# One attention and feed-forward kernel: the first pair's weights with their own scale and memory in the opening stage, and one GpSimd subtraction per off-diagonal unit

### What does this kernel compute?

```python
x = L0_attn_x                                   # 1 x 2048 x 128
xn = _layernorm(x)
x = x + L0_attn(xn, wq, w_kv_down, w_k_up, w_v_up, wo) + L0_ffn(xn, weight, gamma, beta)
xn = _layernorm(x)
x = x + L1_attn(xn, ...) + L1_ffn(xn, ...)
# L0_attn: 16 heads of 64, latent of 64, rotary positions, causal mask
q = x @ wq.T;  latent = x @ w_kv_down.T;  k = latent @ w_k_up.T;  v = latent @ w_v_up.T
q = q * cos + rotate_half(q) * sin              # k in the same way
probs = softmax(q @ k.T / 8 + causal)           # 2048 x 2048 for each head
out = (probs @ v) @ wo.T
```

### What was edited?

The first pair's columns of `wqT` and `wkT` are loaded ahead of the rest and get a scale of their own; the other seven pairs get a second scale, taken while the first pair is rotated, and each head group its own factor for the exponential. `WQ` has memory of its own, no longer shared with the probabilities. The rounded weights keep two versions (plain and with the halves swapped) so that the 64 rows of a head lie together: one transfer stacks them where two of 32 rows did. The order of the first transfers, of the small products of wv and wo (`latent_to_model`) and of the first three units' scores changes. The raw transposed x is read from its PSUM bank, and a copy of it is dropped. Scaling of the other pairs' weights moves from GpSimd to ScalarE. For a unit off the diagonal GpSimd subtracts both key tiles in one instruction.

```diff
-STACKS = tuple(tuple((j * (HD // 2), (2 * j + slot) * (HD // 2)) for j in range(2)) for slot in range(2))
...
-MODEL_AFTER = (2, 5)
+MODEL_AFTER = (13, 15)
+REST_MAX_AFTER, REST_TURN_AFTER, REST_SPREAD_AFTER = (3, 5), 6, 7
...
-SCORES_AFTER = AHEAD * PER_SLOT - 5
+SCORES_AFTER = (12, 16, 20)
...
-        WQ = RAW[:, 0:WCOLS]
-        WKU = RAW[:, WCOLS:2 * WCOLS]
+        WKU = RAW[:, PBUF * 2 * CH - WCOLS:]
...
+        def raw_rows(w, a, b, swapped):
+
+            return w[:, a * WB:b * WB].rearrange("p (r h c) -> p r h c", h=2, c=WB // 2)\
+                [:, :, :, swapped * (HD // 2):swapped * (HD // 2) + HD]
+
+        def rounded_rows(w, a, b, swapped):
+
+            return w[:, a * 2 * P:b * 2 * P].rearrange("p (r s h c) -> p r s h c", s=2, h=2, c=HD)[:, :, swapped, :, :]
...
-            sp.dma_start(WQ[:, :], wqT).then_inc(w_in[0], 16)
+            sp.dma_start(first_block(WQ), first_block(wqT)).then_inc(w_in[0], 16)
             for half in range(2):
-                sp.dma_start(WKU[half * L:half * L + L, :], wkT).then_inc(w_in[1], 16)
+                sp.dma_start(first_block(WKU)[half * L:half * L + L, :], first_block(wkT)).then_inc(w_in[0], 16)
             for half in range(2):
                 cs = slice(half * 2 * CH, (half + 1) * 2 * CH)
                 sp.dma_start(COS[:, cs], cosT[:, cs]).then_inc(t_in[half], 16)
                 sp.dma_start(SIN[:, cs], sinT[:, cs]).then_inc(t_in[half], 16)
+            sp.dma_start(WQ[:, WB:], wqT[:, WB:]).then_inc(w_in[1], 16)
+            for half in range(2):
+                sp.dma_start(WKU[half * L:half * L + L, WB:], wkT[:, WB:]).then_inc(w_in[2], 16)
...
-                for at, of in STACKS[slot]:
-                    sp.dma_start(QS[at:at + HD // 2, slot, cs], SG[of:of + HD // 2, 0, cs]).then_inc(stacked[slot][half], 16)
-                    for low in range(2):
-                        sp.dma_start(KK[HD * low + at:HD * low + at + HD // 2, slot, cs], SG[of:of + HD // 2, 2, cs])\
-                            .then_inc(stacked[slot][half], 16)
+                rows_ = slice(HD * slot, HD * slot + HD)
+                sp.dma_start(QS[0:HD, slot, cs], SG[rows_, 0, cs]).then_inc(stacked[slot][half], 16)
+                for low in range(2):
+                    sp.dma_start(KK[HD * low:HD * low + HD, slot, cs], SG[rows_, 2, cs]).then_inc(stacked[slot][half], 16)
                 sp.wait_ge(low_ready, n)
-                for at, of in STACKS[slot]:
-                    sp.dma_start(QS[HD + at:HD + at + HD // 2, slot, cs], SG[of:of + HD // 2, 1, cs])\
-                        .then_inc(stacked[slot][half], 16)
-                for at, of in STACKS[slot]:
-                    sp.dma_start(QM[at:at + HD // 2, slot, cs], SG[of:of + HD // 2, 0, cs]).then_inc(stacked_low[slot][half], 16)
-                    sp.dma_start(KL[at:at + HD // 2, slot, cs], SG[of:of + HD // 2, 3, cs]).then_inc(stacked_low[slot][half], 16)
+                sp.dma_start(QS[HD:P, slot, cs], SG[rows_, 1, cs]).then_inc(stacked[slot][half], 16)
+                sp.dma_start(QM[0:HD, slot, cs], SG[rows_, 0, cs]).then_inc(stacked_low[slot][half], 16)
+                sp.dma_start(KL[0:HD, slot, cs], SG[rows_, 3, cs]).then_inc(stacked_low[slot][half], 16)
...
+            def first_keys(cs, ready):
+
+                for low in range(2):
+                    sp.dma_start(KK[HD * low:HD * low + HD, 0, cs], SG[0:HD, 2, cs]).then_inc(ready, 16)
...
             sp.wait_ge(high_ready, NCH)
+            sp.dma_start(QS[0:HD, 0, :], SG[0:HD, 0, :]).then_inc(first_stack, 16)
             sp.wait_ge(low_ready, NCH)
-            for at, of in STACKS[0]:
-                for low in range(2):
-                    sp.dma_start(QS[HD * low + at:HD * low + at + HD // 2, 0, :], SG[of:of + HD // 2, low, :])\
-                        .then_inc(first_stack, 16)
-            for at, of in STACKS[0]:
-                sp.dma_start(QM[at:at + HD // 2, 0, :], SG[of:of + HD // 2, 0, :]).then_inc(first_low, 16)
-            sp.wait_ge(high_ready, NCH + 2)
-            first_keys(0, first_stack)
+            sp.dma_start(QS[HD:P, 0, :], SG[0:HD, 1, :]).then_inc(first_stack, 16)
+            for c in range(2):
+                sp.wait_ge(high_ready, NCH + c + 1)
+                first_keys(slice(c * CH, (c + 1) * CH), first_quarter[c])
+            sp.dma_start(QM[0:HD, 0, :], SG[0:HD, 0, :]).then_inc(first_low, 16)
             sp.wait_ge(high_ready, 2 * NCH)
-            first_keys(1, second_half)
+            first_keys(slice(2 * CH, S), second_half)
+            mrow(0, 0)
             sp.wait_ge(low_ready, 2 * NCH)
-            for at, of in STACKS[0]:
-                sp.dma_start(KL[at:at + HD // 2, 0, :], SG[of:of + HD // 2, 3, :]).then_inc(first_low, 16)
+            sp.dma_start(KL[0:HD, 0, :], SG[0:HD, 3, :]).then_inc(first_low, 16)
             stack(0, 1, 0)
+            mrow(0, 1)
             stack(0, 1, 1)
-            mrow(0, 0)
-            mrow(0, 1)
             mrow(0, 2)
...
+            def turn_maxima(k, columns, n):
+
+                pe.wait_ge(am_ready, k + 1)
+                if k:
+                    pe.wait_ge(iv_ready, k)
+                pe.transpose(OU[0:n, 0:P], columns, mat(IDENT)).then_inc(am_turned, 1)
+
+            def spread_maxima(k, n):
+
+                pe.wait_ge(dg_ready, k + 1)
+                pe.matmul(OU[:, P:P + n], ONES[0:n, :], DG[0:n, k, 0:n], start=True, stop=True,
+                          skip_group_check=True).then_inc(am_spread, 1)
...
+                    if e == 2 and not a:
+                        pe.wait_ge(w_low, 2)
...
+                    if a == REST_TURN_AFTER:
+                        turn_maxima(1, AM[:, 6:8], 2)
+                    if a == REST_SPREAD_AFTER:
+                        spread_maxima(1, 2)
...
+                    if a in MODEL_AFTER:
+                        latent_to_model(MODEL_AFTER.index(a))
...
-                    if a in MODEL_AFTER:
-                        latent_to_model(MODEL_AFTER.index(a))
-                    if a == SCORES_AFTER:
+                    if a == SCORES_AFTER[0]:
                         pe.wait_ge(gg_copied, 2)
                         pe.wait_ge(zt_copied, NCH)
                         pe.wait_ge(lats_used, 2)
                         pe.sem_inc(unit_summed, PBUF)
-                        pe.wait_ge(first_low, 64)
+                        pe.wait_ge(first_low, 32)
                         pe.wait_ge(kl_ready, 1)
-                    if SCORES_AFTER <= a < SCORES_AFTER + LAG:
-                        g = a - SCORES_AFTER
+                    if a in SCORES_AFTER:
+                        g = SCORES_AFTER.index(a)
...
+            v.wait_ge(w_in[0], 48)
+            v.tensor_reduce(AM[:, 0:1], first_block(WQ), AX.X, ALU.max, apply_absolute_value=True)
+            v.tensor_reduce(AM[:, 2:3], first_block(WKU), AX.X, ALU.max, apply_absolute_value=True).then_inc(am_ready, 1)
             split(0)
-            v.wait_ge(w_in[0], 16)
-            v.tensor_reduce(AM[:, 0:1], WQ[:, :], AX.X, ALU.max, apply_absolute_value=True)
-            v.wait_ge(w_in[1], 32)
-            v.tensor_reduce(AM[:, 2:3], WKU[:, :], AX.X, ALU.max, apply_absolute_value=True).then_inc(am_ready, 1)
-            split(1)
-            v.wait_ge(std2_ready, 1)
-            v.reciprocal(RD2[:, :], SD[:, :]).then_inc(rd2_ready, 1)
+
+            def rest_max(k):
+
+                v.wait_ge(w_in[k + 1], 16 + 16 * k)
+                last = v.tensor_reduce(AM[:, 6 + k:7 + k], (WQ, WKU)[k][:, WB:], AX.X, ALU.max, apply_absolute_value=True)
+                if k:
+                    last.then_inc(am_ready, 1)
+
+            def rest_scales():
+
+                v.wait_ge(am_spread, 2)
+                link(v.tensor_scalar(AMG[:, 6:8], OU[:, P:P + 2], 1e-30, None, ALU.max))
+                powers_of_two(6, 8).then_inc(iv_ready, 1)
...
-                act.activation(XNT[:, c * CH:(c + 1) * CH], B4[c], ACT.Copy)
...
+            def rest_weights():
+
+                act.wait_ge(iv_ready, 2)
+                for k, raw, hi in ((1, WKU, WKH), (0, WQ, WQH)):
+                    for s in range(2):
+                        last = act.activation(rounded_rows(hi, 1, PAIRS, s), raw_rows(raw, 1, PAIRS, s), ACT.Copy,
+                                              scale=IV[:, 6 + k:7 + k])
+                    last.then_inc(w_rounded, 1)
+                for n, (k, raw) in enumerate(((1, WKU), (0, WQ))):
+                    act.wait_ge(w_rounded, n + 1)
+                    act.activation(raw[:, WB:], raw[:, WB:], ACT.Copy, scale=IV[:, 6 + k:7 + k]).then_inc(w_high, 1)
+
             for k in range(2 * NCH):
                 if k < NCH:
                     latent_high(k)
+                if k == NCH - 1:
+                    rest_weights()
...
+            def rest_low(k, done):
+
+                raw, hi, lo = ((WQ, WQH, WQL), (WKU, WKH, WKL))[k]
+                pool.wait_ge(w_high, done)
+                for s in range(2):
```

(209 more changed lines are left out.)

### What did one profiled run look like?

One profiled execution on the slowest core, in us unless ns is written; L12 is line 12 of the kernel. 1 busy time (PEld: TensorE's weight loads), 2 busy tenths in 40 slices (PEclk: granted clock), 3 DMA queues, 4 the chain that ended last, 5 costly groups with the idle time before them and its releaser, 6 DMA issues.

```text
span 807.9 us, 24693 instructions
## 1 busy us (share of the span) xinstructions
PE 761.1 (94%) x9959; PEld 503.2 (62%) x9959; DVE 660.5 (82%) x1609; ACT 492.4 (61%) x855; POOL 651.4 (81%) x713
## 2 busy tenths in 40 slices
PE   2767999999999999999999999999999999999887
PEld 1323666766676666766676667666666667676534
DVE  6876898888989899888888897889888987774684
ACT  6733666566656667565656665666656566666554
POOL 1735999889988989899978999898989999999200
PEclk9967999999999999999999999999999999999999
DMA  8341011110012011201111001301120112100224
GB/s 260 96 106 27 3 42 41 38 44 25 19 47 75 2 41 42 67 16 42 34 42 47 22 22 46 76 3 41 41 72 12 41 35 58 32 3 2 54 52 105
DMA packets 28354, 37.72 MB, mean 47 GB/s; under 512 B 8400, under 2 KB 13648, under 8 KB 28240
## 3 DMA queue, kind: packets, MB, share of 16 engines
q1 hardware_dynamic: 28240, 36.14, 17.6%
HBM read 6.69 MB, written 1.05 MB: 10 GB/s over the span
## 4 chain that ended last, share of the span: by engine, by line
PE 67%; DVE 19%; issue 5%; ACT 4%; SPq 3%; DMA 2%; ACTq 0%; DVEq 0%
PE ST L598 12%; PE ST L599 11%; PE WK L576 11%; PE OO L618 6%; PE OO L616 6%; PE OO L620 6%; DVE MP L1060 5%; DVE WK L1109 2%; DVE XN L1112 2%; DVE WK L1056 2%; DMA PR<-wkT 2%; DVE XN L1117 1%; PE ST L602 1%; PE WK L628 1%; PE WK L564 1%
## 5 line engine op out<-in xcount | busy, mean ns | idle before, releaser
L1516 POOL TENSOR_TENSOR PL<-PR 128x512 f16<-128x512 f32 (+3 forms) x640 | 565.8, 916 | 78.2 <-ACT PR L1349 75.0
L1349 ACT ACTIVATE PR<-ST,SC 128x512 f32<-128x512 f32 (+3 forms) x640 | 378.9, 621 | 208.3 <-PE ST L599 125.2
L1060 DVE TENSOR_REDUCE MP<-WK 128x1 f32<-128x512 f32 x384 | 260.0, 685 | 69.8 <-PE WK L576 68.1
L616 PE MATMUL OO<-LS,PR 128*128 128x65 f16 x2176 | 230.7, 192 | 0.5 <-POOL PL L1516 0.2
L618 PE MATMUL OO<-LS,PR 128*128 128x64 f16 x2176 | 230.3, 193 | 0.0
L620 PE MATMUL OO<-LS,PL 128*128 128x65 f16 x2176 | 229.7, 192 | 0.0
L598 PE MATMUL ST<-QS,KK 128*128 128x512 f16 (+3 forms) x640 | 222.9, 348 | 7.1 <-DMA QM<-MT 4.9
L576 PE MATMUL WK<-KK,QS 128*128 128x512 f16 (+3 forms) x640 | 223.8, 353 | 4.6 <-DMA KK<-SG 3.9
L599 PE MATMUL ST<-QM,KL 65*128 65x512 f16 (+3 forms) x640 | 224.2, 350 | 0.0
L616 PEld LDWEIGHTS OO<-LS,PR 128*128 128x128 bf16 x2176 | 201.7, 97 | 27.9 <-POOL PL L1516 0.9
L618 PEld LDWEIGHTS OO<-LS,PR 128*128 128x128 bf16 x2176 | 200.1, 97 | 23.1
(11 more groups left out here) (250 smaller groups left out, 833.8 us busy)
## 6 DMA issues: line engine op xcount, KB each, us to landing
KK<-SG SPq DMA_DIRECT2D x128, 64.0 KB, 2.0
QS<-SG SPq DMA_DIRECT2D x120, 64.0 KB, 2.0
QM<-SG SPq DMA_DIRECT2D x60, 64.0 KB, 2.0
KL<-SG SPq DMA_DIRECT2D x60, 64.0 KB, 2.0
SG<-COS SPq DMA_DIRECT2D x16, 128.0 KB, 2.3
X<-x SPq DMA_DIRECT2D x4, 256.0 KB, 3.7
COS<-cosT SPq DMA_DIRECT2D x2, 512.0 KB, 10.7
SIN<-sinT SPq DMA_DIRECT2D x2, 512.0 KB, 16.6
```

Of the source, the lines that this page charges most:

```text
L616: pe.matmul(o, PH[:, b, j, ts], LS[:, k0 + j, 0:L + 1], start=(k0 + j + t == 0), stop=False, skip_group_check=True)
L1060: v.tensor_reduce(best, WK[:, bank_of(n), 0:w], AX.X, ALU.max).then_inc(piece_done, 1)
L1349: act.activation(PR[:, g % PBUF, j, n0:CH], ST[:, scores_bank(g, j), n0:CH], ACT.Exp, scale=SC[:, 0:1]).then_inc(probs_ready, 1)
L1516: pool.tensor_tensor(PL[:, b, j, n0:CH], PR[:, b, j, n0:CH], PH[:, b, j, n0:CH], ALU.subtract)\
```

### What were the times without the change?

| | before |
|---|---|
| time, median of 3 runs | 809.5 us (809.05 to 810.01) |
| the profiled execution's own time | 809.71 us |
| its span | 807.9 us |
| mean granted TensorE clock | 0.981 of full speed |
| TensorE busy | 761.1 us (94%) |
| VectorE busy | 660.5 us (82%) |
| GpSimd busy | 651.4 us (81%) |
| ScalarE busy | 492.4 us (61%) |

### What did the forecast say?

The prediction took TensorE to bound the kernel through the loop, so an earlier loop begin is the gain. Savings of 3.5 + 2 + 6, about 11.5 us, gave 798 us, with a range of 793 to 804 us.

### What happened to the run time?

Run time stayed within half a per cent, down by 0.45%.

| | before | after |
|---|---|---|
| time, median of 5 runs each | 809.78 us (809.05 to 810.33) | 805.68 us (804.03 to 806.34) |
| the profiled execution's own time | 809.71 us | 804.16 us |
| its span | 807.9 us | 802.4 us |
| first rotation matmul of the opening stage | 22.58 us | 16.00 us |
| first maximum piece on VectorE | 46.03 us | 48.14 us |

The ratio is 0.9955, with a 95% interval from 0.9942 to 0.9968: faster by 4.1 us by the medians, about a third of the 11.5 us of the sum. The last row says where to look: the loop and what follows it take the same time as before, and the whole difference of the two profiles lies ahead of the loop.

What follows compares the result with a forecast made beforehand.

Steps and rivals of the forecast that it cites:

- the 11.5 us of the sum: Total predicted saving ahead of the loop: 3.5 us at the first maximum piece, 2 from wv/wo products, 6 from the mask row.
- That the loop is bound by TensorE, and its begin is what counts: Loop: TensorE busy 198.5 of 200 us with a fixed amount of work, so only when it begins matters.
- The first rotation some 6 us earlier: Opening stage: 192 of 1536 wkT columns suffice and scales skip two 1.75 us reductions, so rotation starts some 6 us earlier.
- That 3.5 us of it reach the first maximum piece: Opening stage: after VectorE's two reductions and more ScalarE passes, 3.5 us of gain reach the piece then at 46.03 us.
- About 2 us from taking the products of wv and wo out of the maxima: Row maxima before the loop: moving these small products away removes VectorE waits of up to 1.71 us, saving about 2 us.
- About 6 us from the mask row: First scores: half the transfers and the row ahead of the second head's remove VectorE's 6.22 us wait, saving 6 us.
- Nothing counted for GpSimd's joined instruction: Loop: GpSimd may save a little of 1046 ns per tile, but TensorE hardly ever waits there, so no gain counted.
- its late start as the strongest way to a slower kernel (13 us): Loop: start 685 ns later; 0.07 us reaching TensorE in each of 192 units loses 13 us, about 811 us; slower 0.05.
- second and third terms: Before the loop: 2 us from moving the wv and wo products, and 6 us from the mask row's wait.
- its first: Opening stage: 3.5 us of the earlier first rotation reaching the first maximum piece.

### Why the direction was right and the size was not

**The main cause of the measured 4.1 us.** The gain came from the mask row, the small transfer for which the first scores wait: it was worth about as much as the whole change. With nothing but this row put ahead of the second head's transfers, the kernel before took 803.55 us instead of 809.19 (its median over 17 runs). The early start on the first pair's weights, worth some 4 us more, was lost to six ScalarE passes over the other pairs' weights, placed ahead of the first pair's last roundings: with the passes moved behind the first pair the changed kernel took 799.19 us instead of 805.68. In the profiles the account closes: VectorE's first maximum piece (the first block of scores of which it takes the row maxima) came 2.1 us later than before, and the stretch from there to the loop became 7.7 us shorter, so the loop began 5.6 us earlier.

- **That the loop is bound by TensorE, and its begin is what counts: right.** From the loop's first rotation to the end it was 735.4 us before and 735.5 after. The profiled loop began 5.6 us earlier and the span ended 5.5 us earlier.
- **The first rotation some 6 us earlier: right.** It moved from 22.58 to 16.00 us, when 192 columns of each weight replaced 1536 ahead of it.
- **That 3.5 us of it reach the first maximum piece: wrong, and this is the step that failed.** The piece came at 48.14 us, 2.1 us later than before, so 5.6 us of the sum are missing here. The prediction named VectorE's two reductions, which took 1.55 us each as estimated, and "more passes" of ScalarE, which it did not lay out in time. They are six passes, 6.4 us in all, from 33.4 to 39.8 us. Behind them in ScalarE's program stood the rounding of the fourth query chunk, then a feed-forward copy, for which TensorE stood still 3.68 us, and behind TensorE VectorE, for 5.05 us with one chunk left to rotate. With the passes later, and nothing else changed but GpSimd's steps on their results, the first piece came at 42.10 us: 3.9 us ahead of before, where 3.5 had been expected. So the gain was there, and the order of ScalarE's program spent it. Of the 6.0 us between 48.14 and 42.10 some 3.7 are TensorE's later resumption and 2.5 its slower work after the pause, at a lower granted clock (the rows are in the section on the hardware).
- **About 2 us from taking the products of wv and wo out of the maxima: right in size, by another wait than the one named.** The wait of 1.71 us that the prediction cites stands ahead of the first maximum piece, and what TensorE waited for there was a transfer of keys (3.93 us idle until 45.66). The products did cost something in the middle: VectorE stood still for 0.54 and 1.59 us behind TensorE's two groups of them (`OO<-PL,ON`). In the kernel before:

```profile
45.66 0.49 PE L576 MATMUL WK<-KK,QS 128*128 128x128 f16 x3 [3.93 <-DMA KK<-SG]
46.08 1.17 PE L533 MATMUL OO<-PL,ON 64*64 64x128 f32 x16
49.56 1.97 PE L533 MATMUL OO<-PL,ON 64*64 64x128 f32 x16
```

```profile
47.82 0.70 DVE L1056 CUSTOM_DVE_ANT_0 WK<-WK,WM 128x512 f32<-128x512 f32 x1 [0.54 <-PE WK L576]
52.11 0.69 DVE L1060 TENSOR_REDUCE MP<-WK 128x1 f32<-128x512 f32 x1 [1.59 <-PE WK L576]
```

In the changed kernel both groups end before the first maximum piece, and the two waits, 2.1 us, have no successor. From the first piece to the loop's first rotation it took 26.44 us before, 21.05 with the row's order alone, and 18.76 in the changed kernel; the last 2.3 us are what the products and the rest of the new order give together, and no run moves the products alone.
- **About 6 us from the mask row: right.** With the row's order alone that stretch fell from 26.44 to 21.05 us, by 5.4 us, and the kernel was 5.6 us faster by the medians. It was the order that did it: that run kept all the transfers of 32 rows, so halving their number was not needed for it. What halving alone would give was not run.
- **Nothing counted for GpSimd's joined instruction, and its late start as the strongest way to a slower kernel (13 us): nearly right, and the danger hardly came.** With two instructions again the changed kernel took 806.47 us, not distinguishable from 805.68, though GpSimd was busy 27 us longer. From the first to the last division of a head's output in the loop it took 675.2 us with two instructions and 675.9 joined, so the joined form cost some 0.7 us: 0.004 us a unit, where 0.07 had been feared.

The sum was therefore near in its second and third terms and wrong by its first, which had the wrong sign. The medians (4.1 us) and the two profiles (5.5 us) differ, as executions of one kernel here spread over 2 us and more; what is said of single terms is read from profiles and has that uncertainty.

### What carries over to other kernels?

When a change moves work to an engine with idle time, don't only add up its durations: find its place in that engine's program, and follow who waits for the instruction behind it. Six microseconds of passes on an engine that was 61% busy made TensorE wait 3.7 us and VectorE 5.1; the same passes ten microseconds later left the maxima within 0.2 us of their time. And look at what stands ahead of a small transfer that gates a stage: moving one row forward in a queue was worth 5 us without any work saved.

### What did the runs show of the hardware?

TensorE's pause was followed by a second cost. Windows of the changed kernel, then of the one with the passes moved behind the first pair (columns: window, length, busy us of PE, PEld, DVE, ACT and POOL, granted clock, DMA share, GB/s):

```profile
38.00:41.60 3.60, 0.01 (x1) 0.00 (x0) 1.97 (x4) 3.60 (x6) 1.16 (x2) 1.00 0.03 7
41.60:48.00 6.40, 6.27 (x43) 3.98 (x43) 2.08 (x3) 5.56 (x11) 6.40 (x4) 0.59 0.72 160
```

```profile
38.00:42.00 4.00, 3.85 (x43) 2.45 (x41) 3.90 (x7) 3.77 (x8) 1.16 (x1) 1.00 0.40 94
```

After the idle 3.6 us the granted clock was 0.59 in the mean of the next window: most of it at the lower of the two levels, 1.2 GHz. Where TensorE did the same kind of work without the pause it stayed at 1.00, 2.4 GHz. From its start to the next one's, a matmul of 512 columns took 0.43 us at the lower level, and 0.22 us at the full clock. The Trainium skill (TensorE: Matmul & The Clock Gate, section "Wait — 56ns, not 53.3ns?") gives 426.7 and 215.7 ns from start to start for 512 columns at the two levels; the trace agrees. The same stretch of TensorE's work, from the feed-forward transposes to the first maximum piece, ran in the changed kernel from 41.69 to 47.70 us, and with the later passes from 37.97 to 41.51 us, without a gap in either:

```profile
47.70 1.47 PE L592 MATMUL WK<-KK,QS 128*128 128x128 f16 x4
```

```profile
37.97 0.60 PE L559 MATMUL ST<-MA,XN 128*128 128x128 f32 x4
...
41.51 0.34 PE L592 MATMUL WK<-KK,QS 128*128 128x128 f16 x2
```

That is 6.0 us against 3.5, so 2.5 us more at the lower clock, beside the 3.7 us by which it began later. The loop's first matmuls in the kernel with the later passes met the lower level too (512 columns every 0.43 us from 61.07 us on), and its first two rotations lie 3.73 us apart, against 2.66 in the changed kernel.

The loads at the start vary: the same wait for `wkT` lasted 12.55 us in one execution and 10.38 us in another.
